# Layer norms of an eight-layer hybrid model: the normalising on ScalarE instead of VectorE

## What was changed

The subtraction of the mean and the product with rstd become one ScalarE activation, rstd x + (-mean rstd), per tile. GpSimd makes the bias with two more operations on 128x4 values, one ahead of the power and one behind it. The calls move from the VectorE streams of all layers to the ScalarE streams, at the same planned times; the second norm of the ternary layer (`F_GN`) and of the scan (`S_YN`) go along.

```diff
 def token_scale(pool, k, n, at):
     yield at
     pool.wait_ge(k.stats_ready.sem, k.stats_ready.at(n, 1))
     k.pool_step.done(pool.tensor_scalar(k.ln_var[:, :], k.ln_mv[:, :, 1], 1.0, LN_EPS, ALU.mult, ALU.add))
+    k.pool_step.done(pool.tensor_scalar(k.ln_neg[:, :], k.ln_mv[:, :, 0], -1.0, None, ALU.mult))
     yield at + 0.3
     pool.wait_ge(k.pool_step.sem, k.pool_step.n)
-    pool.tensor_tensor(k.ln_rstd[:, :], k.ln_var[:, :], k.half[:, 0:NT], ALU.pow).then_inc(k.ln_ready.sem, 1)
-
-def normalised(dve, k, n, out, src):
-    dve.wait_ge(k.ln_ready.sem, k.ln_ready.at(n, 1))
-    for t in range(NT):
-        last = dve.tensor_scalar(out[:, t, :], src(t), k.ln_mv[:, t, 0:1], k.ln_rstd[:, t:t + 1], ALU.subtract,
-                                 ALU.mult)
+    k.pool_step.done(pool.tensor_tensor(k.ln_rstd[:, :], k.ln_var[:, :], k.half[:, 0:NT], ALU.pow))
+    yield at + 1.3
+    pool.wait_ge(k.pool_step.sem, k.pool_step.n)
+    pool.tensor_tensor(k.ln_shift[:, :], k.ln_neg[:, :], k.ln_rstd[:, :], ALU.mult).then_inc(k.ln_ready.sem, 1)
+
+def normalised(act, k, n, out, src):
+    act.wait_ge(k.ln_ready.sem, k.ln_ready.at(n, 1))
+    for t in range(NT):
+        last = act.activation(out[:, t, :], src(t), ACT.Identity, bias=k.ln_shift[:, t:t + 1],
+                              scale=k.ln_rstd[:, t:t + 1])
     return last
...
-def ln_apply(dve, k, i):
+def ln_apply(act, k, i):
...
 def ln_out(act, k, i):
+    yield from ln_apply(act, k, i)
     yield LN_XNT
...
 def attention_dve(dve, k, l, a):
     yield from ln_stats(dve, k, a.ln)
-    yield from ln_apply(dve, k, a.ln)
...
 def ternary_act(act, k, l, f):
...
+    yield F_GN
+    normalised(act, k, NORMS[f.ln[l]] + 1, k.gn, lambda t: k.gl[:, t, :]).then_inc(k.gn_ready.sem, 1)
...
 def scan_act(act, k, s):
...
+    yield S_YN
+    normalised(act, k, NORMS[s.ln] + 1, k.xn, lambda t: k.bank(1)[:, t * P:(t + 1) * P]).then_inc(k.yn_ready.sem, 1)
...
 def fp4_act(act, k, l, q):
+    yield from ln_apply(act, k, q.ln[l])
     yield Q_TURN + 1.0
```

More of the change, by code:

```diff
@@ L223, in ln_scale @@
     yield from token_scale(pool, k, NORMS[i], LN_POOL)
-def ln_apply(dve, k, i):
-    yield LN_XN
-    normalised(dve, k, NORMS[i], k.xn, lambda t: k.x[:, t, :]).then_inc(k.xn_ready.sem, 1)
 def ln_turn(pe, k, i, src, ready):
@@ L240, in ln_turn @@
     last.then_inc(k.turned.sem, 1)
+def ln_apply(act, k, i):
+    yield LN_XN
+    normalised(act, k, NORMS[i], k.xn, lambda t: k.x[:, t, :]).then_inc(k.xn_ready.sem, 1)
 def ln_out(act, k, i):
+    yield from ln_apply(act, k, i)
     yield LN_XNT
@@ L728, in ternary_dve @@
     yield from ln_stats(dve, k, f.ln[l])
-    yield from ln_apply(dve, k, f.ln[l])
     for t in range(NT):
@@ L739, in ternary_dve @@
     last.then_inc(k.stats_ready.sem, 1)
-    yield F_GN
-    normalised(dve, k, NORMS[f.ln[l]] + 1, k.gn, lambda t: k.gl[:, t, :]).then_inc(k.gn_ready.sem, 1)
     for c in (1, 3):
@@ L871, in scan_dve @@
     yield from ln_stats(dve, k, s.ln)
-    yield from ln_apply(dve, k, s.ln)
     t = k.bc
@@ L915, in scan_dve @@
     last.then_inc(k.stats_ready.sem, 1)
-    yield S_YN
-    normalised(dve, k, NORMS[s.ln] + 1, k.xn, lambda t: k.bank(1)[:, t * P:(t + 1) * P]).then_inc(k.yn_ready.sem, 1)
     yield S_RES
@@ L1062, in fp4_dve @@
     yield from ln_stats(dve, k, q.ln[l])
-    yield from ln_apply(dve, k, q.ln[l])
     yield Q_GRID
@@ L1365, in batch_tiles @@
     k.ln_var, k.ln_rstd = sb("ln_var", [P, NT]), sb("ln_rstd", [P, NT])
+    k.ln_neg, k.ln_shift = sb("ln_neg", [P, NT]), sb("ln_shift", [P, NT])
     k.xn = area(0, 1).rearrange("p (t c) -> p t c", t=NT)
```

## What the kernel has to compute

```python
def _layernorm(x, axis=-1, eps=1e-05):
    m = jnp.mean(x, axis=axis, keepdims=True)
    v = jnp.var(x, axis=axis, keepdims=True)
    return (x - m) / jnp.sqrt(v + eps)
...
    x = x + attn_a(_layernorm(x));  x = x + ffn(_layernorm(x))
    x = x + attn_b(_layernorm(x));  x = x + ffn(_layernorm(x))
    x = x + ssm(_layernorm(x));     x = x + fp4_ffn(_layernorm(x))
    x = x + attn_c(_layernorm(x));  x = x + fp4_ffn(_layernorm(x))
```

## Baseline

| what | value |
|---|---|
| time, median of 3 | 778.39 us |
| the profiled execution's own time | 782.2 us |
| its span (slowest core) | 780.4 us |
| TensorE busy | 564.3 us (72%) |
| VectorE (DVE) busy | 577.4 us (74%) |
| ScalarE (ACT) busy | 364.5 us (47%) |
| GpSimd (POOL) busy | 144.1 us (18%) |

### Its profile

One profiled execution on the slowest core, in us unless ns is written; L12 is line 12 of the kernel. 1 busy time (PEld: TensorE's weight loads), 2 busy tenths in 40 slices (PEclk: granted clock), 3 DMA queues, 4 the chain that ended last, 5 costly groups with the idle time before them and its releaser, 6 DMA issues.

```text
span 780.4 us, 8376 instructions; the slowest of 8 cores (769.1 to 780.4 us)
## 1 busy us (share of the span) xinstructions
PE 564.3 (72%) x2755; PEld 246.6 (32%) x2755; DVE 577.4 (74%) x1121; ACT 364.5 (47%) x649; POOL 144.1 (18%) x151
## 2 busy tenths in 40 slices
PE   3149687889943797798987767386357897999675
PEld 1102122324320532232333545165224322232235
DVE  5858993768485989487747968998758884774496
ACT  2104554566731265456677522642120564667431
POOL 4600550000120011000003531344310110000111
PEclk9556989999986889899999998679666898999887
DMA  5320022000032001300000000000030022000000
GB/s 133 81 81 1 1 83 80 2 2 1 1 95 95 0 2 48 115 2 2 1 1 1 1 0 1 0 1 0 21 121 22 1 83 81 2 1 1 1 0 28
DMA packets 21340, 23.28 MB, mean 30 GB/s; under 512 B 4528, under 2 KB 18864, under 8 KB 21296
## 3 DMA queue, kind: packets, MB, share of 16 engines
q1 hardware_dynamic: 21296, 22.74, 9.7%
HBM read 12.57 MB, written 9.96 MB: 29 GB/s over the span
## 4 chain that ended last, share of the span: by engine, by line
PE 40%; DVE 30%; issue 10%; DMA 9%; ACT 5%; SPq 4%; POOL 2%; DVEq 0%; ACTq 0%; POOLq 0%
PE ps L432 9%; PE ps L390 8%; DVE nm L622 8%; PE ps_core L409 8%; DMA K<-parts 5%; DVE work L898 2%; SPq L338 2%; DVE work L206 2%; DMA parts<-work 2%; PE ps L363 2%; PE ps L676 2%; ACT work L511 2%; DMA Q<-maxT 1%; POOL work L865 1%; PE ps L685 1%
## 5 line engine op out<-in xcount | busy, mean ns | idle before, releaser
L622 DVE TENSOR_REDUCE nm<-ps 128x1 f32<-128x512 f32 x384 | 250.8, 684 | 109.4 <-PE ps L390 107.3
L511 ACT ACTIVATE work<-ps_core 128x512 f32<-128x512 f32 x384 | 215.5, 596 | 135.7 <-PE ps_core L409 133.8
L390 PE MATMUL ps<-K,Q 112*128 112x512 bf16 x384 | 165.4, 436 | 81.0 <-DMA K<-parts 47.0
L409 PE MATMUL ps_core<-Q,K 114*128 114x512 bf16 x384 | 151.4, 404 | 14.3 <-ACT work L511 9.7
L432 PE MATMUL ps<-work,vx 128*16 128x512 f32 x768 | 106.1, 626 | 2.1 <-ACT work L511 1.9
L390 PEld LDWEIGHTS ps<-K,Q 112*128 112x128 bf16 x384 | 38.0, 100 | 174.5 <-DVE nm L622 105.7
L196 POOL TENSOR_SCALAR ln_var<-ln_mv 128x4 f32<-128x4 f32 x22 | 4.8, 218 | 424.1 <-DVE ln_mv L188 353.3
L409 PEld LDWEIGHTS ps_core<-Q,K 114*128 114x128 bf16 x384 | 36.6, 99 | 118.4 <-ACT work L511 80.2
L904 DVE TENSOR_TENSOR_SCAN work<-work 128x512 f32<-128x512 f32 x32 | 53.5, 1672 | 0.9
L865 POOL TENSOR_TENSOR work<-work 128x512 f32<-128x512 f32 x32 | 40.6, 1268 | 45.1 <-DVE work L904 45.1
L776 PE MATMUL ps<-work,s_sel 96*128 96x512 bf16 x64 | 23.6, 444 | 27.5 <-DVE work L898 21.2
(11 more groups left out here) (180 smaller groups left out, 764.2 us busy)
## 6 DMA issues: line engine op xcount, KB each, us to landing
parts<-work SPq DMA_DIRECT2D x12, 384.0 KB, 3.4
Q<-parts SPq DMA_DIRECT2D x24, 192.0 KB
K<-parts SPq DMA_DIRECT2D x24, 192.0 KB
parts<-work SPq DMA_DIRECT2D x12, 256.0 KB, 3.3
parts<-work SPq DMA_DIRECT2D x12, 128.0 KB, 2.4
Q<-maxT SPq DMA_DIRECT2D x96, 2.0 KB
x<-in_x SPq DMA_DIRECT2D x2, 256.0 KB, 5.2
out<-x SPq DMA_DIRECT2D x2, 256.0 KB, 2.3
```

The source lines that it names most:

```text
L390: pe.matmul(k.bank(f % 2), k.Q[h % 2][0:PRODUCTS, h // 2, t * P:(t + 1) * P], k.K[0:PRODUCTS, h // 2, :], start=True, stop=True).then_inc( ...
L409: pe.matmul(k.core_bank(n % CORE_BANKS), k.K[0:ROWS, h // 2, kt * P:(kt + 1) * P], k.Q[h % 2][0:ROWS, h // 2, :], start=True, stop=True).t ...
L511: act.activation(k.pr[:, u % PROBS, :], k.core_bank(u % CORE_BANKS), ACT.Exp, scale=SOFTMAX_SCALE)\
L622: dve.tensor_reduce(k.nm[:, t, g, place:place + 1], k.bank(max_bank("scores", n)), AX_X, ALU.max)\
```

## Measured

The kernel now needs 2.0% more time.

The changed kernel takes 797.78 us (median of 4 runs, 796.86 to 799.96) against 779.97 us for the kernel before, taken beside it: a ratio of 1.0205 with a 95% interval of 1.0166 to 1.0244. It is slower by some 16 to 18 us, and the interval lies across 2%. The profiled execution took 798.47 us with a span of 796.6 us; before it was 782.2 and 780.4 us.

A forecast was written before the change was run, and what follows sets the result against it. The prediction took a chain of waits, changing engine every microsecond or so, to bound the kernel. Terms of +5, +5, -6 and +5 us were summed to about +8 us, giving 786 us, range 772 to 799.

The forecast's parts named there:

- The four terms of the forecast: Longer normalising on the chain +5, GpSimd's extra operations +5, VectorE's relief -6, exponentials delayed on ScalarE +5 us.
- The pieces on ScalarE: Normalising on the chain: 0.45 us per 128-wide, 0.78 per 512-wide piece; chain part grows 15.6 to 21 us, +5.
- GpSimd was put at 0.5 us per norm: Two small operations around the power, about 0.22 us each plus hand-over; seen ten times in 22 norms, +5 us.
- VectorE's relief: Off the chain, 18 us leave VectorE, so its maxima and scans run earlier; a third counts, -6 us.
- ScalarE's work would delay the other entry: Off the chain, 24 us of new ScalarE work delays exponentials, TensorE having two score banks; a fifth counts, +5 us.
- The named way to a slower kernel: ScalarE, blocked on readiness, stops the other batch's exponentials 1 us in each of 22 norms: about 800 us; no own chance.

## Afterwards

### Why the prediction held in its direction and fell short in its size

The time was put at 786 us (+8) with a range of 772 to 799. Measured were 797.8 us beside 780.0 us: slower, inside the range, with about twice the forecast loss. The interval, 1.66% to 2.44%, lies across the 2% line beyond which it was given one chance in five. The four terms of the forecast, 5.4, 5, -6 and 4.8 us, add up to +9 and not to +8, which matters little beside the error.

**The main cause of the measured outcome** is that each layer norm hands over later: from its last statistic to its last normalised piece the 22 norms took 79.7 us before and 103.0 us after, +23.3 us. GpSimd's two extra operations, which make ScalarE's bias, give 17.2 of that and ScalarE's longer pieces 8.7; 2.6 us were absorbed because ScalarE was there a little sooner after readiness. The clearest evidence is the changed kernel with those two operations left out (16.2 us less hand-over, ScalarE's work and its places in the order as they are): its ratio to the kernel before was 1.0049 (1.0013 to 1.0085) instead of 1.0205 (1.0166 to 1.0244). With the two operations kept and the pieces shortened by their two per-partition operands (18.5 us less hand-over, but also 16 us less work on ScalarE) it was 1.0033. That is 12 to 13 us for 16 to 18 us of hand-over, about three quarters.

**The pieces on ScalarE were estimated at 0.45 and 0.78 us.** They took 0.481 and 0.797 us. But a norm's four pieces overlap, on VectorE more than on ScalarE: from first start to last end they took 1.11 us on VectorE and 1.65 on ScalarE, wide ones 1.91 and 2.92. The forecast had added single durations, 1.4 to 1.8 and 2.2 to 3.1; the growth per norm was 0.54 rather than 0.4, and 1.0 rather than 0.9 for the wide ones. What this part alone cost on the chain, put at +5 us, no run isolates: the kernel with short pieces made them shorter than they had been on VectorE, 24.8 us in all against 32.2 before and 40.9 after the change. The estimate of the operands' price was good: without them a piece took 296 instead of 481 ns. The Trainium skill (ScalarE: Activation LUTs, What ACT_TABLE_LOAD costs) gives an ACTIVATE as 186 + 0.833 N ns, plus about 93 ns for each per-partition pointer operand, and an overlap of about 93 ns between neighbours; the traces agree, with 296 and 481 ns at 128 columns, 612 and 797 ns at 512, and 1.65 us for four pieces of 481 ns.

**GpSimd was put at 0.5 us per norm, seen ten times, +5 us. This is the step that failed.** The place, GpSimd between statistics and reader, was right, and the size was not. It took 0.78 us per norm on average (49.7 less 32.5 us, over 22): 0.61 us where a norm is alone, and 2.2 us more than before where two norms meet on GpSimd, because in its fixed order the first norm's last product stands behind the other norm's power. That happens twice in full. And it counted for more than ten times 0.5 us: leaving it out of the changed kernel was worth 1.56 points, about 12 us for 16.2 us of hand-over. With VectorE normalising, the same two operations cost only 5.2 us (ratio 1.0067), as VectorE came to the norms 15.0 us after readiness in sum and used up 7.2 us of that. ScalarE used up hardly any: it came 13.8 us after readiness without the two operations and 12.4 us with them.

**That off the chain VectorE's relief would give 6 us back** is not borne out and not refuted: with VectorE's 88 instructions put back into the changed kernel, as work that nobody reads, the ratio was 1.0218 (1.0161 to 1.0275) against 1.0205 (1.0166 to 1.0244), a difference of 1 us with a margin of 5.4. VectorE's idle time in front of the maxima grew after the change, from 107.3 to 121.5 us of waiting for scores: much of what it was given it spent waiting.

**That ScalarE's work would delay the other entry, +5 us**, agrees with what was measured: the same waits and activations added to the kernel before, with no norm delayed by them, took 8.3 us (4.1 to 12.5), of which 2.7 us the waits. This is the second part of the loss. It isn't independent of the first, since the changed kernel without GpSimd's two operations has the same work and took only 0.49% more than the kernel before.

**The named way to a slower kernel had the time (800 us) but not the cause.** It had ScalarE, blocked on the norms' readiness, stop the other entry's exponentials. ScalarE did stand 59.3 us in front of norms, yet such waits alone, added to the kernel before, cost 2.7 us (ratio 1.0035), and the changed kernel with pieces shortened to 296 and 612 ns has 63.9 us of them at a ratio of 1.0033. Most of that idle time took the place of idle time behind it: ScalarE's waits for the transposed tiles of the normalisations and for scores fell by 68.0 us in sum. The Trainium skill (TensorE: Matmul & The Clock Gate, Architectural detail: the array is 16× 32×32, not 1× 128×128) says that ScalarE's and VectorE's queues are strict FIFO. The trace agrees, with 11.14 us of idle time in front of one norm and nothing of the other entry run in it; what such waits cost was small here, 2.7 us in all.

What stays open: the parts don't add up to better than a few tenths of a per cent. GpSimd's operations alone (0.67%) and ScalarE's waits and work alone (1.06%) leave 0.3 points for longer pieces less relief, and the changed kernel without GpSimd's two operations sits below ScalarE's part alone (0.49% against 1.06%, intervals overlapping). A relief worth about half a point would explain that; the run made for it can't tell it from nothing.

Part of the loss may pass through TensorE's clock. In the profiled runs its busy time grew from 563.7 to 569.7 us (median core) at a mean granted clock of 0.861 before and 0.847 after, so up to 6 us of the loss are slower products. No run tests whether the longer waits lowered the clock. The kernel with short pieces had 568.2 us at 0.848 and was nearly as fast as the kernel before, so the clock alone doesn't explain the loss. That kernel and the one without GpSimd's operations also compute other values than the rest; whether the values matter for the time was not tested.

### What to carry to other kernels

When work moves to an idler engine, don't count engine time but the way of the one value that everybody waits for: here 29 us less busy time on the fuller engine were outweighed by 23 us more between statistics and normalised tile, and by 38 us more work on the engine that serves the other entry. Measure a group of back-to-back instructions from first start to last end, since their single durations hide how much they overlap. An extra step in a short chain on an engine shared in fixed order costs its own length where the chain runs by itself (0.61 us here), and the neighbour's chain on top where two of them meet (2.2 us in all). Idle time in front of an instruction isn't a cost until it is known what would have run behind it.

### What the runs showed of the hardware that was not expected

Four VectorE pieces of 341 ns (128x128, two per-partition scalars) span 1.11 us, four ScalarE pieces of 481 ns span 1.65 us, and without per-partition operands four of 296 ns span 0.91 us: at 128 columns ScalarE is then faster than VectorE is with its two. On GpSimd an operation on 128x4 values is recorded with 0.20 to 0.23 us but costs 0.3 us in a dependent chain, two of them 0.61 us per norm. Beside GpSimd's operations on 128x512 values (1.26 to 1.28 us each) three VectorE pieces of 342 ns took about 1.3 us each. Idle time of 59.3 us in front of one line, the eighth largest entry in the list of all waits, says little by itself: the same waits without the work cost 2.7 us.
